# Transposes of a unit in one run and one copy, first stacks by pairs of heads, and the feed-forward eight units earlier, in a differential-attention layer

**Trace summary.** The page is one execution under the profiler, slowest core; times in us unless marked ns, Lnnn a source line. Parts: engine busy times, 40 slices in busy tenths (PEclk is TensorE's granted clock), DMA queues, the critical chain, the costliest instruction groups (busy, mean ns, idle before and its releaser), DMA issues.

```text
span 1307.5 us, 30455 instructions
## 1 busy us (share of the span) xinstructions
PE 1200.7 (92%) x11434; PEld 943.2 (72%) x11434; DVE 1005.9 (77%) x1857; ACT 1015.3 (78%) x2009; POOL 977.1 (75%) x649
## 2 busy tenths in 40 slices
PE   9699899899989999778999999999999999999798
PEld 7477687789767777556777777777777777777543
DVE  2478687887979889676888888888888888888433
ACT  3478687877878878787988988989989889899231
POOL 1388687767878878797888888888888888887122
PEclk9799899999989999899999999999999999999899
DMA  8668869676694875935261707161717172421200
GB/s 257 180 207 227 245 185 255 198 195 181 192 259 159 240 223 176 304 85 131 67 142 52 184 18 179 58 162 50 176 44 162 46 164 73 120 67 46 86 1 33
DMA packets 134178, 190.50 MB, mean 146 GB/s; under 512 B 14096, under 2 KB 74512, under 8 KB 133648
## 3 DMA queue, kind: packets, MB, share of 16 engines
q1 hardware_dynamic: 134032, 188.55, 53.0%
HBM read 133.83 MB, written 54.66 MB: 144 GB/s over the span
## 4 chain that ended last, share of the span: by engine, by line
PE 44%; DVE 17%; issue 12%; DMA 10%; ACT 9%; SPq 6%; POOL 1%; ACTq 0%; DVEq 0%; POOLq 0%
PE psum L433 9%; DVE nmax L805 9%; PE psum L420 9%; PE psum L477 8%; DMA k_st<-qk_parts 7%; PE psum L446 6%; SPq L1200 4%; PE psum L527 4%; ACT mixT L639 3%; PE psum L581 3%; ACT e L631 3%; PE psum L502 2%; DMA qk_parts<-p_out_hi 2%; PE psum L591 1%; DVE f_half_gate L891 1%
## 5 line engine op out<-in xcount | busy, mean ns | idle before, releaser
L805 DVE TENSOR_REDUCE nmax<-psum 128x1 f32<-128x1024 f32 x512 | 623.6, 1218 | 123.9 <-PE psum L433 121.8
L631 ACT ACTIVATE e<-psum,nmax 128x1024 f32<-128x1024 f32 x512 | 574.0, 1121 | 184.5 <-DVE nmax L805 180.4
L1082 POOL TENSOR_TENSOR e<-e 128x1024 f32<-128x1024 f32 x254 | 604.0, 2378 | 21.1
L1079 POOL TENSOR_SCALAR e<-e,coef 128x1024 f32<-128x1024 f32 x254 | 285.3, 1123 | 208.3 <-DVE coef L816 207.3
L433 PE MATMUL psum<-k_st,q_st 96*128 96x512 f32 x1024 | 369.0, 442 | 61.5 <-DMA k_st<-qk_parts 27.3
L446 PE MATMUL psum<-ident,e 128*128 128x128 f32 x2048 | 313.3, 275 | 0.6 <-ACT mixT L639 0.6
L639 ACT ACTIVATE mixT<-psum 128x512 f32<-128x512 f32 x512 | 307.0, 600 | 4.8 <-PE psum L446 4.8
L446 PEld LDWEIGHTS psum<-ident,e 128*128 128x128 f32 x2048 | 248.8, 142 | 84.6 <-issue 23.4
L433 PEld LDWEIGHTS psum<-k_st,q_st 96*128 96x128 f32 x1024 | 168.2, 192 | 118.1 <-ACT e L631 38.9
L477 PE MATMUL psum<-mixT,v_st 128*32 128x128 f32 x4096 | 126.7, 276 | 2.5
L477 PEld LDWEIGHTS psum<-mixT,v_st 128*32 128x32 f32 x4096 | 109.3, 111 | 15.4 <-DVE f_g_lo L901 8.1
(11 more groups left out here) (109 smaller groups left out, 1265.8 us busy)
## 6 DMA issues: line engine op xcount, KB each, us to landing
k_st<-qk_parts SPq DMA_DIRECT2D x192, 256.0 KB, 6.2
q_st<-qk_parts SPq DMA_DIRECT2D x180, 128.0 KB, 4.6
q_raw<-in_wff SPq DMA_DIRECT2D x48, 352.0 KB, 4.0
qk_parts<-p_out_lo SPq DMA_DIRECT2D x64, 256.0 KB, 3.7
qk_parts<-p_out_hi SPq DMA_DIRECT2D x64, 256.0 KB, 4.0
p_w_raw<-in_w SPq DMA_DIRECT2D x40, 256.0 KB, 4.4
v_st<-v_rows SPq DMA_DIRECT2D x16, 512.0 KB, 4.1
w_ternary<-q_tern SPq DMA_DIRECT2D x24, 176.0 KB, 4.4
```

Of the source, the lines that this page charges most:

```text
L631: nc.scalar.activation(e[:, n % E_RING, a, :], score_bank[a].rearrange("p b k -> p (b k)"), ACT.Exp, bias=nmax[:, a, n % 2:n % 2 + 1], acc ...
L805: nc.vector.tensor_reduce(nmax[:, a, n % 2:n % 2 + 1], score_bank[a], axis=AX.XY, op=ALU.max, negate=True).then_inc(maxed[a], 1)
L1079: nc.gpsimd.tensor_scalar(e[:, n % E_RING, 1, :], e[:, n % E_RING, 1, :], coef[:, n % SUMS:n % SUMS + 1], 1.0, ALU.mult, ALU.mult).then_in ...
L1082: nc.gpsimd.tensor_tensor(e[:, n % E_RING, 0, :], e[:, n % E_RING, 0, :], e[:, n % E_RING, 1, :], ALU.add).then_inc(blended_pool, 1)
```

**Starting point.**

| | before |
|---|---|
| time, median of 3 runs | 1306.84 us (1306.53 to 1309.8) |
| profiled execution: its own time, its span | 1309.25 us, 1307.5 us |
| busy share PE, PEld, DVE, ACT, POOL | 92%, 72%, 77%, 78%, 75% |
| chain that ended last, by engine | PE 44%, DVE 17%, issue 12%, DMA 10%, ACT 9%, SPq 6% |
| TensorE busy, granted clock, DMA share at 28 to 47 us | 5.17 of 19 us, 0.67, 1.05 |
| the same at 1100 to 1200 us | 94.92 of 100 us, 1.00, 0.30 |
| the same at 1200 to 1250 us | 41.08 of 50 us, 0.86, 0.24 |

**Reference program.**

```python
q1, k1, q2, k2, v = (heads(x @ w.T) for w in (q1_w, k1_w, q2_w, k2_w, v_w))
attn1 = softmax(einsum('bhqd,bhkd->bhqk', q1, k1) / sqrt(32))
attn2 = softmax(einsum('bhqd,bhkd->bhqk', q2, k2) / sqrt(32))
o = einsum('bhqk,bhkd->bhqd', attn1 - lam * attn2, v)       # lam: one number a head
x = layernorm(x + merge_heads(o) @ o_w.T)
h = silu(x @ ternary(w1).T) * (x @ ternary(w3).T)           # hidden width 1365
out = layernorm(x + h @ ternary(w2).T)
```

**Change tried.** One run of eight transposes, after the scores of map 0, replaces two runs of four, and one ScalarE copy of 1024 columns, after the exponential of map 0, replaces two of 512. The stacks of the first step are loaded by pairs of heads: the first pair of all six jobs, then the second. TILE0 goes from 112 to 104. In the tail, two residuals and one normalisation move into the loop's last units, the hidden products use three pairs of PSUM banks, and the first three hidden chunks are computed for 384 tokens early and for the last 128 later.

```diff
-TILE0 = 112
+TILE0 = 104
...
-    l_hidden_banks = [(6, 7), (2, 3)]
-    l_down_bank = [0, 1, 4, 5]
+    l_hidden_banks = [(6, 7), (0, 1), (2, 3)]
+    l_early = slice(0, (QT - 1) * P)
+    l_late = slice((QT - 1) * P, QB)
+    l_down_bank = [4, 5, 2, 3]
...
-        if n == 0:
-            pe.wait_ge(stack0_in[a], 144)
+        if n in (0, 2):
+            pe.wait_ge(stack0_in[a][n // 2], 144)
...
-    def flip(pe, n, t):
-        if t == 0:
-            ...
+    def flip(pe, n):
...
         if n:
-            pe.wait_ge(evacuated[t], n)
-        for c in range(4):
-            last = nc.tensor.transpose(flip_bank[t][:, c * P:(c + 1) * P],
-                                       e[:, n % E_RING, 0, (4 * t + c) * P:(4 * t + c + 1) * P], ident[:])
-        last.then_inc(flipped[t], 1)
+            pe.wait_ge(evacuated, n)
+        for c in range(SC):
+            last = nc.tensor.transpose(flip_bank[:, c // 4, c % 4 * P:(c % 4 + 1) * P], e[:, n % E_RING, 0, c * P:(c + 1) * P], ident[:])
+        last.then_inc(flipped, 1)
...
-    def last_hidden(pe, f):
-        if f == 0:
+    def last_hidden(pe, f, tokens):
+
+        if tokens == l_late:
             pe.wait_ge(l_y_lo_ok, QT)
-            pe.wait_ge(step[1], 2 * NTILE)
-            pe.wait_ge(o_lo_ok, NQ)
-        elif f == 1:
-            pe.wait_ge(l_step, 2 * QT)
+        elif tokens == l_early:
+            pe.wait_ge(l_y_lo_ok, QT - 1)
+            if f == 0:
+                pe.wait_ge(step[1], 2 * NTILE)
+                pe.wait_ge(o_lo_ok, NQ)
+            else:
+                pe.wait_ge(l_step, 3 if f == 1 else 2 * QT - 1)
         else:
-            pe.wait_ge(l_gate_ok, f - 1)
+            pe.wait_ge(l_gate_ok, f - 2)
...
-                if 0 <= u - LAG < UNITS:
-                    flip(pe, u - LAG, a)
+                if 0 <= u - LAG < UNITS and a == 0:
+                    flip(pe, u - LAG)
                 side_job(pe, u - 1 + a, 1 - a)
...
         last_flip(pe, 0)
         last_flip(pe, 1)
+        last_flip(pe, 2)
         last_project(pe, 3)
-        last_flip(pe, 2)
+        last_hidden(pe, 0, l_early)
         last_flip(pe, 3)
-        for f in range(FC):
-            last_hidden(pe, f)
+        last_hidden(pe, 1, l_early)
+        last_hidden(pe, 2, l_early)
+        for f in range(3):
+            last_hidden(pe, f, l_late)
+        for f in range(3, FC):
+            last_hidden(pe, f, slice(0, QB))
...
-    def evacuate(act, n, t):
-        if n >= T_RING and t == 0:
+    def evacuate(act, n):
+        if n >= T_RING:
             act.wait_ge(pv_done, (n - T_RING) // G + 1)
-        act.wait_ge(flipped[t], n + 1)
-        nc.scalar.activation(mixT[:, n % T_RING, 4 * t:4 * t + 4, :], flip_bank[t].rearrange("p (c q) -> p c q", q=P),
-                             ACT.Copy).then_inc(evacuated[t], 1)
+        act.wait_ge(flipped, n + 1)
+        nc.scalar.activation(mixT[:, n % T_RING, :, :], flip_bank.rearrange("p t (c q) -> p (t c) q", q=P), ACT.Copy).then_inc(evacuated, 1)
...
-                if 0 <= u - LAG < UNITS:
-                    evacuate(act, u - LAG, a)
+                if 0 <= u - LAG < UNITS and a == 0:
+                    evacuate(act, u - LAG)
                 if a == 0:
                     scalar_take(act, u - 1)
...
-        last_residual(dve, 0)
-        last_residual(dve, 1)
-        last_normalise(dve, 0, 0)
         last_normalise(dve, 0, 1)
         last_residual(dve, 2)
...
+            if u in (UNITS + 3, UNITS + 4):
+                last_residual(dve, u - UNITS - 3)
             vector_take(dve, u - 1)
+            if u == UNITS + 4:
+                last_normalise(dve, 0, 0)
...
-            sp.dma_start(stack[slot * DH:(slot + 1) * DH, :, a, tokens].bitcast(F32),
-                         qk[0, m, lo, 0:P, tokens].rearrange("(h d) t -> d h t", h=G)).then_inc(stack0_in[a], 16)
+            sp.dma_start(stack[slot * DH:(slot + 1) * DH, heads, a, tokens].bitcast(F32),
+                         qk[0, m, lo, pair * 2 * DH:(pair + 1) * 2 * DH, tokens].rearrange("(h d) t -> d h t", h=2)).then_inc(stack0_in[a][pair], 16)
...
-        for p in range(HEAD_JOBS):
+        for p in range(6):
             store_job(sp, p)
-            if 1 <= p <= 6:
-                load_first_stack(sp, p - 1)
+            if p:
+                load_first_stack(sp, p - 1, 0)
+        load_first_stack(sp, 5, 0)
+        for p in range(6):
+            load_first_stack(sp, p, 1)
+            if p in (0, 3):
+                store_job(sp, 6 + p // 3)
...
-                if u == out_slot(t) - 3:
+                if u == out_slot(t) - (3 if t else 1):
                     load_tile(sp, t)
```

More of the change, by code:

```diff
@@ L274, in main_block @@
     score_bank = [psum[:, 2 * a:2 * a + 2, :] for a in range(2)]
-    flip_bank = [psum[:, 4 + t, :] for t in range(2)]
+    flip_bank = psum[:, 4:6, :]
     pv_bank = psum[:, SIDE + 1, 0:P]
@@ L286, in main_block @@
     exped = [sem(f"a_exped{a}") for a in range(2)]
-    flipped = [sem(f"a_flipped{t}") for t in range(2)]
-    evacuated = [sem(f"a_evacuated{t}") for t in range(2)]
+    flipped = sem("a_flipped")
+    evacuated = sem("a_evacuated")
     o_stored = [sem(f"a_o_stored{i}") for i in range(2)]
@@ L303, in main_block @@
     o_lo_ok = sem("a_o_lo_ok")
-    stack0_in = [sem(f"a_stack0_in{a}") for a in range(2)]
+    stack0_in = [[sem(f"a_stack0_in{a}{k}") for k in range(2)] for a in range(2)]
     lam_in = sem("a_lam_in")
@@ L435, in scores @@
         last.then_inc(scored[a], 1)
-    def flip(pe, n, t):
-        if t == 0:
[L439 to L442, removed]
-        if n:
-            pe.wait_ge(evacuated[t], n)
-        for c in range(4):
-            last = nc.tensor.transpose(flip_bank[t][:, c * P:(c + 1) * P],
-                                       e[:, n % E_RING, 0, (4 * t + c) * P:(4 * t + c + 1) * P], ident[:])
-        last.then_inc(flipped[t], 1)
+    def flip(pe, n):
+        if blended_by_vector(n):
+            pe.wait_ge(blended_dve, n + 1 - POOL_UNITS[n + 1])
+        else:
+            pe.wait_ge(blended_pool, POOL_UNITS[n + 1])
+        if n:
+            pe.wait_ge(evacuated, n)
+        for c in range(SC):
+            last = nc.tensor.transpose(flip_bank[:, c // 4, c % 4 * P:(c % 4 + 1) * P], e[:, n % E_RING, 0, c * P:(c + 1) * P], ident[:])
+        last.then_inc(flipped, 1)
     def wait_for_bank(pe, s):
@@ L471, in values @@
         if part_ == 0:
-            for t in range(2):
-                pe.wait_ge(evacuated[t], G * (qn + 1))
+            pe.wait_ge(evacuated, G * (qn + 1))
             pe.wait_ge(v_in, 16 * (qn // QT + 1))
@@ L559, in last_flip @@
     def last_flip(pe, tt):
-        pe.wait_ge(evacuated[tt % 2], UNITS)
+        pe.wait_ge(evacuated, UNITS)
         if tt >= 2:
@@ L580, in last_hidden @@
                 for c in range(KC):
-                    last = nc.tensor.matmul(psum[:, l_hidden_banks[f % 2][m], :], ffn.w13[:, m, c, f * P:(f + 1) * P], yp[:, c, :],
-                                            start=k == 0, stop=k == 2 * KC - 1)
+                    last = nc.tensor.matmul(psum[:, l_hidden_banks[f % 3][m], tokens], ffn.w13[:, m, c, f * P:(f + 1) * P],
+                                            yp[:, c, tokens], start=k == 0, stop=k == 2 * KC - 1)
                     k += 1
-            last.then_inc(l_hidden, 1)
+            if tokens != l_early:
+                last.then_inc(l_hidden, 1)
     def last_down(pe, tt):
@@ L629, in exponentials @@
         if n >= E_RING and a == 0:
-            act.wait_ge(flipped[1], n - E_RING + 1)
+            act.wait_ge(flipped, n - E_RING + 1)
         nc.scalar.activation(e[:, n % E_RING, a, :], score_bank[a].rearrange("p b k -> p (b k)"), ACT.Exp,
@@ L748, in last_tanh @@
             act.wait_ge(l_gate_half, f - 1)
-        nc.scalar.activation(tail.th[:, f % 2, :], psum[:, l_hidden_banks[f % 2][0], :], ACT.Tanh, scale=facs[:, 0:1]).then_inc(l_tanhed, 1)
+        nc.scalar.activation(tail.th[:, f % 2, :], psum[:, l_hidden_banks[f % 3][0], :], ACT.Tanh, scale=facs[:, 0:1]).then_inc(l_tanhed, 1)
     def last_gate_hi(act, f):
@@ L990, in last_gate @@
             dve.wait_ge(l_g_lo_ok, f - 1)
-        nc.vector.scalar_tensor_tensor(tail.gated[:, f % 2, :], tail.th[:, f % 2, :], 1.0, psum[:, l_hidden_banks[f % 2][0], :],
+        nc.vector.scalar_tensor_tensor(tail.gated[:, f % 2, :], tail.th[:, f % 2, :], 1.0, psum[:, l_hidden_banks[f % 3][0], :],
                                        ALU.add, ALU.mult).then_inc(l_gate_half, 1)
@@ L994, in last_gate @@
         dve.wait_ge(l_gate_half, f + 1)
-        nc.vector.scalar_tensor_tensor(tail.gated[:, f % 2, :], tail.gated[:, f % 2, :], GSCALE, psum[:, l_hidden_banks[f % 2][1], :],
+        nc.vector.scalar_tensor_tensor(tail.gated[:, f % 2, :], tail.gated[:, f % 2, :], GSCALE, psum[:, l_hidden_banks[f % 3][1], :],
                                        ALU.mult, ALU.mult).then_inc(l_gate_ok, 1)
@@ L1010, in vector_tail @@
         last_y_lo(dve, 0)
+        last_y_lo(dve, 1)
```

(10 more changed lines are left out.)

**Effect.** The edit cost 2.2% of the run time.

| | before | after |
|---|---|---|
| time, median | 1308.32 us (1306.53 to 1311.32, 4 runs) | 1337.64 us (1333.54 to 1342.29, 4 runs) |
| ratio to before | | 1.0223, 95% interval 1.02 to 1.0245 |
| profiled execution: its own time, its span | 1309.25 us, 1307.5 us | 1342.29 us, 1340.4 us |
| busy share PE, PEld, DVE, ACT, POOL | 92%, 72%, 77%, 78%, 75% | 91%, 70%, 75%, 75%, 73% |

The kernel is slower by 2.2%, some 29 us. The profiled execution of the kernel after is the slowest of its four, 4.7 us above their median, so its span lies 33 us above that of before.

The account below looks back on a forecast made before the run. The prediction took hidden units to be bound by a ring through ScalarE and VectorE, 4.13 us a unit. Its terms, +27 - 7 - 14 - 2 = +4, gave 1311 us, range 1288 to 1326 us.

Parts of the forecast that it names:

- term for the ring: Hidden units, ScalarE and VectorE: the joined copy adds about 0.5 us a turn, felt four or five times a tile: +27 us.
- the rival: Second map's scores, in the ScalarE order run: TensorE's run of eight transposes delays them; no gain, 1330 us or more.
- the sum of the gains: Start, tail and transposes: gains of 7, 14 and 2 us, set against a loss of 27 us.
- Start: First scores, put at 46.78 us behind transfers: half of the stack bytes come later, saving 7 us.
- Tail and base: Kernel's end: last down products and residual chain leave, early hidden products fill TensorE's gap; together 14 us saved.
- Transposes in a row: TensorE: eight transposes in one run may save 2 us.
- way to the other side: Hidden units: growth felt in half the turns, start and tail giving more; about 1294 us; faster by over 0.3%: 0.40.

**Why the forecast had the direction right and the size wrong.**

The kernel became 2.2% slower, 1337.64 us against 1308.32. The forecast was 1311 us, and its range ended at 1326 us. That the direction came true says little: slower had a chance of 0.41 and faster one of 0.40.

**The main cause** was forecast: in a hidden unit ScalarE goes from exponential to copy to tanh, VectorE's gate waits for the tanh, the next maximum stands behind the gate, and the next exponential waits for that maximum. Of the two copies of 512 columns one lay in this ring and one outside. Joined, all 1024 columns lie inside it. The ring grew from 4.13 to 4.56 us, by the copy's 0.49 to 0.91 us, and a tile of 12 units from 51.33 to 54.04 us, over twelve tiles some 33 us. With the two copies and two runs of transposes put back alone the kernel took 1307.5 us, 30 us less; with the join as the only change the old kernel took 1349.69 us, 39 us more than without it in the same series (1310.21 us).

The forecast's term for the ring, 27 us, is thus a little short, and that it came so near was in part luck. It counted four or five turns of the ring a tile, all in hidden units. The growth of a tile, 2.7 us, is that of about six turns, but only four of the six hidden units grew (from 4.14 to 4.26 us to 4.56); three units with a value product and the one behind the output projection grew by 0.4 us as well, and two others gave 0.2 us each back. In the value-product units the same ring runs through the transposed factors in place of the tanh. The chain through the unit behind the output projection, and through the two that gave time back, was not followed.

**It is the place, not the width.** Issued as two halves at the same place, the copy made the kernel still slower (1348.36 us). With the copy left whole and only the order on ScalarE changed, tanh first, about two thirds came back (1317.98 us), but of the 2.7 us a tile only about half (52.63 us a tile), while TensorE's run of eight transposes stayed as it was. So the rival, that eight transposes in a row hold up the second map's scores, does not explain those 20 us. The last 10 us are not separated: the copy then stands behind the tanh, TensorE's next transposes wait for it 46.2 us in all, against 26.6 us in the changed kernel, and VectorE's maximum waits 185.8 us for scores, against 118.7. That both banks are filled by one run and emptied by one copy, so that the next run must wait for all of it, fits this, but was not tested by itself; a kernel with the run of eight and the second half copied at its old place would test it.

**The step that failed is the sum of the gains.** The forecast set 23 us against the ring: 7 from the start, 14 from the tail, 2 from the transposes. With the two copies put back, all other parts together measured 0.9973 of the old time, about 3 us; beside the join they brought some 10 to 12 us (1337.64 us against 1349.69 with the join as the only change; by the two ratios 10). Either way it is at most about half.

- Start, 7 us forecast. The forecast read 46.78 us as the start of the first scores; that was the second map of the first unit, whose first map's scores began at 37.92 us. The 7 us did come, but for one unit: the first maximum stood 6.7 us earlier (33.3 against 40.0 us). The third unit, which needs the second half of the stacks, was only 3.7 us earlier, and by unit 16 the changed kernel had no lead left. Loading the stacks whole again, in the kernel with two copies, changed nothing that can be measured (0.9977 against 0.9973): the pairs were 3.9 us ahead at unit 16 and 1.0 us at unit 96. Starting the loop earlier is worth only what the units behind it keep.
- Tail and base, 14 us forecast: the tail did shorten. From the last unit's first maximum to the end of the span it is 103.6 us before and 92.5 us after, 11 us. But the forecast counted the move of the feed-forward as free, and the units 96 to 116, which hold the first tile now, took 99.3 us where they took 84.3. There TensorE stood still for 6.8 us ahead of the first tile's output projection, whose loads were issued at 536.28 to 537.26 us, behind stack loads, and landed 6.3 to 7.7 us later. The change issues them one unit ahead, the kernel before three; a wait of 6.8 to 8.1 us at this place stands in every trace with the moved feed-forward and the short lead, and in none without, but no run changed the lead alone. With the base and this lead set back the kernel took 1339.68 us, the same as the changed one: what the middle saves, tiles and tail lose.
- Transposes in a row, 2 us forecast: no run showed such a gain. TensorE's transposes were busy for 274.6 us where they had been for 313.3, and the kernel with the join as the only change was 3.6 us later at unit 96, not earlier.

The forecast's way to the other side, that the ring would be felt in half of its turns, did not come either: a tile lost 2.7 us, where two or so turns would have cost it about 1 us.

The Trainium skill, page "Perfetto Trace Analysis", section "Optimizing Scalar/DVE Operations", says that grouping into larger operations can improve throughput if the engine is saturated, and that where Scalar or Vector is not saturated but makes other engines wait, breaking up instructions may let work be done sooner. These traces agree in part. ScalarE was busy for 449 of the 500 us from 700 to 1200 us in the kernel before, and joining freed it of only 0.05 us a copy. Breaking the copy up at its place made the kernel slower (1348.36 us); breaking it up paid where the second half stood outside the ring (1307.5 us).

**What to carry to other kernels.**

Before joining two operations on an engine, find the ring that they stand in: follow the chain of waits from one unit to the same instruction of the next, and count how much of the joined work now lies between its links. Here the second copy stood outside the ring of the hidden units; moved into it, it lengthened their turns from 4.13 to 4.56 us, although ScalarE became less busy. A gain at the start, or side jobs moved into empty slots, counts only after it has been followed through to the next point where something waits; here the start's lead was down to 1 us by unit 96, and the tail's gain was paid for in the units into which the work was moved.

**What was not expected of the hardware.**

One copy of 1024 columns took 1.02 us where the exponential of the same size took 1.12, and in hidden units it held ScalarE 0.91 us, against 0.95 us for two copies of 512: joining them saved only 0.05 us. The three loads of the first tile, issued 4 us behind stack loads, took 6.3, 6.8 and 7.7 us to land; the medians of twelve tiles are 2.9, 3.3 and 5.0 us.
